# An attention kernel whose score products use half of TensorE's rows each, with two rings of PSUM banks

### What does this kernel compute?

```python
q = jnp.transpose(zt_prev + pos_enc(C, Tq, zt_prev.dtype)[None], (0, 2, 1))
kv = jnp.transpose(za + pos_enc(C, Tk, za.dtype)[None], (0, 2, 1))
q = layer_norm(q, ln_q_g, ln_q_b)
kv = layer_norm(kv, ln_kv_g, ln_kv_b)
Q = split(q @ Wq)
K = split(kv @ Wk)
V = split(kv @ Wv)
attn = jnp.einsum('bhqd,bhkd->bhqk', Q, K) / math.sqrt(DH)
ctx = jnp.einsum('bhqk,bhkd->bhqd', jax.nn.softmax(attn, axis=-1), V)
ctx = jnp.transpose(ctx, (0, 2, 1, 3)).reshape(B, Tq, C)
y = ctx @ Wo
r = y + q
h = layer_norm(r, ffn_ln_g, ffn_ln_b)
h = jax.nn.gelu(h @ W1 + b1, approximate=False) @ W2 + b2
out = h + r
```

### What does the change do?

The product of the two rests is dropped from the scores, so a head needs 48 rows and two for its maxima; two heads share the 128 partitions, one in each half. `scores` reads the half `j % 2`, and the `max_scores` that follows it the other half. PSUM is shared out anew: a ring of four banks that ScalarE empties (scores, transposes, projections, values), a ring of three that VectorE empties (`max_scores`, transposed maxima, output projection), and one for `prob_value`; the tables `A_AT` and `D_AT` say at which step and head a product is made. ScalarE now copies projections out whole; the splits into rounded part and rest, the normalisation of both inputs and the scaling of the context go to GpSimd. VectorE splits the maxima before they are transposed, a step earlier than before. `place_max` becomes two DMAs and is issued from the queue of SyncE, in order with all other copies, instead of ScalarE's. The copy of the normalised queries goes through DRAM, inputs are loaded three batches ahead, and the feed-forward weights are loaded and split at the start.

The core of the diff:

```diff
--- before.py
+++ after.py
...
-TERMS = 4
-REST = TERMS * D
-MROW = P - 2
+TERMS = 3
+HALF = P // 2
+MROW = TERMS * D
...
-    LEAD = KC + 2
-    STACK = TERMS * DMA
-    SCALE = float(D) ** -0.5
-
-
+    LEAD = KC + 3
...
+    A_AT = {(0, 0): ("t_out", 1, "k", 0), (0, 1): ("v", 0, 2), (0, 2): ("t_out", 1, "k", 1), (0, 3): ("v", 0, 3),
+            (1, 1): ("t_out", 1, "q", 0), (1, 3): ("t_out", 1, "q", 1),
+            (2, 3): ("proj", 1, "k", 0), (3, 3): ("proj", 1, "q", 0),
+            (4, 1): ("proj", 1, "k", 1), (4, 3): ("proj", 1, "q", 1),
+            (6, 1): ("t_in", 2, "k", 0), (6, 3): ("t_in", 2, "k", 1),
+            (7, 1): ("t_in", 2, "q", 0), (7, 3): ("t_in", 2, "q", 1),
+            (14, 3): ("v", 1, 0), (15, 3): ("v", 1, 1)}
+    D_AT = {(1, 1): ("max", 0, 1), (5, 1): ("max", 0, 2), (9, 1): ("max", 0, 3), (13, 1): ("max", 1, 0),
+            (10, 3): ("wo", -1, 0), (12, 1): ("wo", -1, 1), (14, 3): None, (15, 3): None}
+    A_BANKS, D_BANKS = 4, 3
...
+    def ring(order, banks):
+        number, bank, before, count = {}, {}, {}, [0]
+        for slot, tile in enumerate(order):
+            if tile is not None:
+                number[tile], bank[tile] = count[-1], slot % banks
+                before[tile] = count[slot - banks + 1] if slot >= banks else 0
+            count.append(count[-1] + (tile is not None))
+        return number, bank, before, count[-1]
...
-        stacks = sb("stacks", [P, NG, 2, PAIR, CT, T], F32R)
+        stacks = sb("stacks", [P, NG, 2, PAIR, T], F32R)
...
-                    for i in range(PAIR):
-                        rows = slice((g * PAIR + i) * D, (g * PAIR + i + 1) * D)
-                        for kp in range(2):
-                            for qp in range(2):
-                                to = (2 * kp + qp) * D
-                                sp.dma_start(stacks[to:to + D, g, :, i, :, :].bitcast(F32),
-                                             parts[rows, kp:qp + 3:qp + 2 - kp, :, :].bitcast(F32)
-                                             ).then_inc(stacked[PAIR * g + i], DMA)
+                    for n in "kq":
+                        wait_apart(sp, kq_lo[n], b * CT + CT)
+                    if not zero(b):
+                        wait_apart(sp, a_made, a_upto("sc", b - 1, (g + 1) * KC - 1, HG - 1))
+                    else:
+                        sp.wait_ge(cleared, CT)
+                    for h in range(CT):
+                        rows = slice((g * CT + h) * D, (g * CT + h + 1) * D)
+                        for term, (kp, qp) in enumerate(((0, 0), (0, 1), (1, 0))):
+                            to = h * HALF + term * D
+                            sp.dma_start(stacks[to:to + D, g, :, :, :].bitcast(F32),
+                                         parts[rows, kp:qp + 3:qp + 2 - kp, :, :].bitcast(F32)
+                                         ).then_inc(stacked[g], DMA)
+
+                def place_max(b, g):
+                    wait_apart(sp, d_taken, d_upto("max", b, g))
+                    for part in range(2):
+                        sp.dma_start(stacks[MROW + part:P:HALF, g, 1, :, :].bitcast(F32),
+                                     m_both[part * HG * KC:(part + 1) * HG * KC, :].bitcast(F32)
+                                     ).then_inc(m_placed[g], DMA)
...
+                    place_max(b, 1)
+                    if not first:
                         load_ctx(b - 1)
-                    if load_more:
-                        load(b + 2, "k")
-                        load(b + 2, "q")
-                    if not first:
                         spread_inverse(b - 1)
                     store_pv(b, 0)
+                    place_max(b, 2)
                     if not last:
                         fill_stack(b + 1, 0)
+                    if not first:
+                        load_q(b - 1)
+                    if load_more:
+                        load(b + 3, "k")
+                        load(b + 3, "q")
                     store_pv(b, 1)
                     if not last:
                         fill_stack(b + 1, 1)
+                    place_max(b, 3)
+                    if not last:
                         fill_stack(b + 1, 2)
                     if not first:
                         store_r(b - 1)
-                    keep_q(b)
+                    store_pv(b, 2)
                     if not last:
-                        save_q(b + 1)
-                    store_pv(b, 2)
+                        place_max(b + 1, 0)
...
+                def ln_split(b, n):
+                    last_read = ("v", b - 1, KC - 1) if n == "k" else ("proj", b - 1, "q", CT - 1)
+                    wait_apart(pool, a_made, a_upto(*last_read))
+                    for t in range(CT):
+                        wait_apart(pool, a_taken, a_upto("t_out", b, n, t))
+                        pool.tensor_copy(ln_parts[n][:, 0, t, :], ln[n][:, t, :]).then_inc(ln_hi[n], 1)
+                    for t in range(CT):
+                        wait_apart(pool, ln_hi[n], b * CT + t + 1)
+                        pool.tensor_tensor(ln_parts[n][:, 1, t, :], ln[n][:, t, :],
+                                           ln_parts[n][:, 0, t, :].bitcast(F32), ALU.subtract
+                                           ).then_inc(ln_lo[n], 1)
+
+                def kq_split(b):
+                    for g in range(NG):
+                        wait_apart(pool, stacked[g], b * STACK)
+                    for t in range(CT):
+                        for n in "kq":
+                            wait_apart(pool, a_taken, a_upto("proj", b, n, t))
+                            pool.tensor_copy(hi[n][:, t, :], full[n][:, t, :]).then_inc(kq_hi[n], 1)
+                        for n in "kq":
+                            wait_apart(pool, kq_hi[n], b * CT + t + 1)
+                            pool.tensor_tensor(lo[n][:, t, :], full[n][:, t, :], hi[n][:, t, :].bitcast(F32),
+                                               ALU.subtract).then_inc(kq_lo[n], 1)
...
+                    ln_split(b + 1, "k")
+                    ln_split(b + 1, "q")
+                    kq_split(b + 1)
+                    if first:
+                        split_ffw_weights()
+                    else:
+                        ctx_split(b - 1)
+                    if tokens_more:
+                        tokens(b + 2)
+                    if load_more:
+                        add_pos(b + 3, "k")
+                        add_pos(b + 3, "q")
...
+                    act.activation(probs[:, s % 2, j, :], a_tile("sc", b, s, j)[:, :], ACT.Exp, scale=SCALE
+                                   ).then_inc(a_taken, 1)
...
-                def place_max(b, g):
-
-                    act.wait_ge(mlo_done, b * NG + g + 1)
-                    act.dma_start(stacks[MROW:MROW + 2, g, 1, :, :, :].bitcast(F32),
-                                 m_both[:, :].bitcast(F32)).then_inc(m_placed[g], DMA)
...
+                    dve.wait_ge(d_made, d_upto("mx", b, q, j))
+                    dve.tensor_reduce(neg_max[:, g % 2, column(j ^ 1, c):column(j ^ 1, c) + 1],
+                                      d_tile("mx", b, q, j)[:, :], AX_X, ALU.max, negate=True
+                                      ).then_inc(d_taken, 1)
...
+                def split_max(b, g):
+                    dve.wait_ge(d_taken, d_upto("mx", b, g * KC + KC - 1, HG - 1))
+                    if not (zero(b) and g < 2):
+                        dve.wait_ge(d_made, d_upto("max", b, g - 2) if g >= 2 else d_upto("max", b - 1, g + 2))
+                    dve.tensor_copy(max_parts[:, g % 2, 0, :], neg_max[:, g % 2, :]).then_inc(mx_hi, 1)
+                    dve.wait_ge(mx_hi, b * NG + g + 1)
+                    dve.tensor_tensor(max_parts[:, g % 2, 1, :], neg_max[:, g % 2, :],
+                                      max_parts[:, g % 2, 0, :].bitcast(F32), ALU.subtract
+                                      ).then_inc(mx_lo, 1)
...
+                    dve.tensor_copy(m_both[:, :], d_tile("max", b, g)[0:2 * HG * KC, 0:P]).then_inc(d_taken, 1)
...
+                    ps = room_d("mx", b, q, j)
+                    rows = slice((j ^ 1) % CT * HALF, (j ^ 1) % CT * HALF + MROW)
+                    k_rows, q_rows = (stacks[rows, g, n, j // CT, :] for n in (0, 1))
+                    pe.matmul(ps[:, :], q_rows[:, c * P:(c + 1) * P], k_rows,
+                              start=True, stop=True).then_inc(d_made, 1)
...
-                    k_rows, q_rows = (stacks[:, g, n, j // CT, j % CT, :] for n in (0, 1))
-                    pe.matmul(sc_ps[j % 2][:, :], k_rows[:, c * P:(c + 1) * P], q_rows,
-                              start=True, stop=True).then_inc(sc_made, 1)
-
-                def prob_value(b, s, first=False):
-
+                        pe.wait_ge(m_placed[g], (b + 1) * 2 * DMA)
+                    ps = room_a("sc", b, s, j)
+                    rows = slice(j % CT * HALF, j % CT * HALF + MROW + 2)
```

(110 more changed lines are left out.)

808 lines of the change are left out of this document (297 added, 511 removed).

### What did one profiled run look like?

How to read it: one execution, slowest core, us unless ns; L and a number is a source line. 1 busy time by engine, 2 the same in 40 slices (tenths; PEclk the granted TensorE clock), 3 DMA queues, 4 the chain that set the end, 5 groups by cost and what they waited for, 6 DMA issues and landing times.

```text
span 1406.6 us, 25182 instructions
## 1 busy us (share of the span) xinstructions
PE 1304.9 (93%) x6656; PEld 794.6 (56%) x6656; DVE 997.4 (71%) x2010; ACT 903.2 (64%) x1670; POOL 376.7 (27%) x316
## 2 busy tenths in 40 slices
PE   5599998999898998999999999999998998899998
PEld 4355554555555554546465555555555444688887
DVE  3677776887676777778777877778686664666664
ACT  4176666675666666667676757676766567567664
POOL 7322222222222232323232323232221003222221
PEclk9699999999999999999999999999999999999999
DMA  4928583858484848484858584858484852222221
GB/s 114 138 52 142 115 144 91 150 110 151 104 144 100 150 88 147 107 149 108 150 115 154 108 158 96 158 112 156 104 151 83 153 127 85 76 90 75 75 89 60
DMA packets 80272, 164.54 MB, mean 117 GB/s; under 512 B 18801, under 2 KB 22385, under 8 KB 80241
## 3 DMA queue, kind: packets, MB, share of 16 engines
q1 hardware_dynamic: 75072, 162.06, 57.7%
q10 hardware_dynamic: 5168, 2.11, 0.6%
HBM read 45.10 MB, written 34.08 MB: 56 GB/s over the span
## 4 chain that ended last, share of the span: by engine, by line
PE 71%; DMA 14%; SPq 5%; issue 3%; DVE 3%; ACT 2%; ACTq 1%; POOL 0%; DVEq 0%; POOLq 0%
PE sc_ps L1090 16%; PE pv_ps L1101 14%; PE mx_ps L1077 13%; DMA stacks<-m_both 10%; SPq L267 4%; DMA stacks<-parts 3%; PE t_ps L1021 3%; PE xc_ps L1047 3%; PE t_ps L1002 2%; PE pv_ps L1157 2%; PE sc_ps L1136 2%; PE xc_ps L1157 2%; PE mx_ps L1136 2%; PE xc_ps L1198 2%; PE t_ps L1026 2%
## 5 line engine op out<-in xcount | busy, mean ns | idle before, releaser
L775 DVE TENSOR_REDUCE neg_max<-mx_ps 128x1 f32<-128x512 f32 x1012 | 656.8, 683 | 284.1 <-PE mx_ps L1077 281.5
L584 ACT ACTIVATE probs<-sc_ps 128x512 f32<-128x512 f32 x1024 | 589.6, 601 | 403.7 <-PE sc_ps L1090 400.2
L1090 PE MATMUL sc_ps<-stacks 128*128 128x512 f32 x1024 | 452.5, 443 | 53.9 <-DMA stacks<-m_both 49.8
L1077 PE MATMUL mx_ps<-stacks 126*128 126x512 f32 x1012 | 418.3, 414 | 15.5 <-DMA stacks<-parts 13.8
L1090 PEld LDWEIGHTS sc_ps<-stacks 128*128 128x128 f32 x1024 | 196.3, 192 | 271.5 <-ACT probs L584 154.9
L1101 PE MATMUL pv_ps<-probs,v_ones 128*32 128x512 f32 x2048 | 278.8, 617 | 0.9 <-ACT probs L584 0.9
L1077 PEld LDWEIGHTS mx_ps<-stacks 126*128 126x128 f32 x1012 | 195.6, 193 | 67.7 <-DVE neg_max L775 26.9
L433 POOL TENSOR_TENSOR ctx_parts<-ctx_raw,ctx_parts 128x512 fp32r<-128x512 f32 x32 | 41.5, 1297 | 407.9 <-ACT ctx_parts L562 407.9
L1101 PEld LDWEIGHTS pv_ps<-probs,v_ones 128*32 128x32 f32 x2048 | 40.6, 108 | 89.0 <-issue 64.8
L425 POOL TENSOR_TENSOR ln_parts_k<-ln_k,ln_parts_k 128x512 fp32r<-128x512 f32 x32 | 41.6, 1301 | 150.0 <-ACT ln_parts_k L558 150.0
L418 POOL TENSOR_SCALAR tok_k<-tok_k,mv_k,rstd_k 128x256 f32<-128x256 f32 x60 | 73.0, 1227 | 2.7 <-POOL rstd_k L412 2.7
(11 more groups left out here) (116 smaller groups left out, 1580.0 us busy)
## 6 DMA issues: line engine op xcount, KB each, us to landing
stacks<-parts SPq DMA_DIRECT2D x512, 128.0 KB, 4.7
ctx_scratch<-pv_sb SPq DMA_DIRECT2D x64, 256.0 KB, 4.9
kv_in<-in_ctx_dram SPq DMA_DIRECT2D x16, 512.0 KB, 6.4
x_in<-in_x_dram SPq DMA_DIRECT2D x16, 512.0 KB, 7.2
q_mid<-ln_q SPq DMA_DIRECT2D x16, 512.0 KB, 2.9
q_res<-q_mid SPq DMA_DIRECT2D x16, 512.0 KB, 4.9
ctx_raw<-ctx_scratch SPq DMA_DIRECT2D x32, 256.0 KB
inv_sum<-inv_scratch SPq DMA_DIRECT2D x32, 256.0 KB
```

The source lines that it names most:

```text
L584: act.activation(probs[:, s % 2, j, :], sc_ps[j % 2][:, :], ACT.Exp, scale=SCALE).then_inc(exp_done, 1)
L775: dve.tensor_reduce(neg_max[:, g % 2, 0, j * KC + c:j * KC + c + 1], source[:, :], AX_X, ALU.max, negate=True).then_inc(mx_done, 1)
L1077: pe.matmul(target[:, :], q_rows[:, c * P:(c + 1) * P], k_rows, start=True, stop=True).then_inc(mx_made, 1)
L1090: pe.matmul(sc_ps[j % 2][:, :], k_rows[:, c * P:(c + 1) * P], q_rows, start=True, stop=True).then_inc(sc_made, 1)
```

### How long did it take before?

| what | value |
|---|---|
| time, median of 3 launches | 1398.45 us (1394.38 to 1408.65) |
| the profiled launch: time, span | 1408.47 us, 1406.6 us |
| PE (TensorE) busy | 1304.9 us, 93% |
| DVE (VectorE) busy | 997.4 us, 71% |
| ACT (ScalarE) busy | 903.2 us, 64% |
| POOL (GpSimd) busy | 376.7 us, 27% |
| packets of the main DMA queue, share of 16 engines' span | 57.7% |
| granted TensorE clock, mean (1.00 is full) | 0.975 |

### Did it help?

The kernel now needs 4.9% more time.

The kernel after took 1465.09 us (median of 4 launches, 1458.9 to 1474.04), the kernel before 1398.49 us beside it: a ratio of 1.0487, 95% interval 1.044 to 1.0534. It is slower, where 1190 us had been predicted. The profiled launch spans 1469.2 us at a mean granted clock of 0.874; before, 1406.6 us at 0.975.

The account below looks back on a forecast made before the run. TensorE was taken to bound the attention loop: 66 us a batch falls to about 50, plus 7 of gaps makes 57; 13 x 16 = 208 us go, so 1398 - 208 = 1190 us, range 1110 to 1290.

Parts of the forecast that it names:

- strongest way to a slower time: Attention loop: halves do not overlap and maxima queue behind fills and stores; about 1475 us; slower by over 1% given 0.08.
- Its other half: Score and maxima products in the slower case: the halves do not overlap, so TensorE keeps its 66 us a batch.
- 1475 us: Whole kernel in the slower case: 1398 + 128 = 1526 us, less some 50 us for lifted work.
- lifted work: Slower case: work taken off engines, such as VectorE's subtractions and normalisations and ScalarE's roundings, gives back some 50 us.
- The chance given to a slower time: Whole kernel: slower by over 1% had 0.08, within 1% 0.04, faster by over 1% 0.88.
- the 5.3 us in which the copies of a stack land: Stack fills in the loop: land 5.3 us after last issue, behind GpSimd's longer splits; one ground for 7 us of gaps.
- if pairs overlap fully, 64 x 0.24 = 15 us a batch go: Score and maxima products in the loop: half-row neighbours run together, taking TensorE from 66 to about 50 us a batch.
- 7 us of gaps: Attention loop: 7 us a batch added for balanced engines and late stack fills, making 57 us a batch.
- TensorE bounds the loop: Attention loop before the change: TensorE busy 263 of 280 us in four batches, with reductions and exps waiting on it.
- the loads of VectorE and ScalarE: Attention loop, per batch: VectorE loses some 4 of 52 us, ScalarE some 4 of 46.5; GpSimd doubles from 20 to about 40.
- the part behind the loop stays within 10 us: Feed-forward and start, outside the attention loop: their time stays within 10 us of before.

### Why was the prediction wrong?

**The main cause of the slower time is the move of the copies of the maxima to the one queue of SyncE.** With this part alone put back into ScalarE's queue, the kernel took 1396.75 us instead of 1465.09 (before: 1398.49). Behind copies of stacks and stores, the copies of the maxima come late: in one batch they landed 8.1 and 8.5 us after their issue (5.9 to 6.2 us in ScalarE's queue, at three places), and one was issued 2.6 us after the maxima were ready. TensorE is idle for them 70.9 us in all (49.8 before), twice in most batches, about 3.1 and 2.0 us. The idle time itself is not all of it: behind the two waits TensorE's clock was granted at half for 13.7 and 6.8 us. Over the launch the mean clock fell from 0.975 to 0.874, as if 370 us had passed at half clock, where it was 2 x 0.025 x 1406.6 = 70 us. Putting the copies back took only 11 us off TensorE's waits for copies (a wait for the next batch's first stack came in their place), but 142 us off the time at half clock, which by an estimate cost 57 us (at half clock 50 products ran in a time in which 84 had run: 40%), and 77 us off the span. The same 6656 products kept TensorE busy 1321.6 us with the move and 1257.8 us without it. Filling the waits with useless products, which brought the clock in the loop from 0.88 to 0.96 (420 to 700 us), made the kernel 21.5 us faster than without them.

**The prediction saw that mechanism, but as the unlikely case.** Its strongest way to a slower time had the maxima queued behind fills and stores, each of 64 groups waiting 2 us more: 128 us. It was right in kind; the runs give 68 us, from two of four groups a batch, and, by the estimate above, mostly through the clock. Its other half, that halves would not overlap, was wrong, so that its 1475 us came near the measured 1465 is luck: it took 128 us for the waits, where the move cost 68, and 50 us back for lifted work, where the rest of the rebuild, with its own new wait, gave back nothing. The chance given to a slower time, 0.08, was too low: the copies' new place in the queue was plain in the diff, and the 5.3 us in which the copies of a stack land were in the sum, but the delay of the maxima was not.

**The step that failed: "if pairs overlap fully, 64 x 0.24 = 15 us a batch go", so that TensorE falls from 66 to 50 us a batch.** It weighs more than the waits: with those for copies taken away and the transposes of the maxima a step later (which changes the numbers computed) the kernel still took 1347.5 us, some 157 us over the forecast. The pairs do overlap: a score product and the next product for the maxima start together (at 684.75 and 684.76 us in one pair), and a pair takes 0.23 us instead of 0.46. The Trainium skill, "TensorE: Matmul & The Clock Gate", section "Part 3: Packing small matmuls — row/col tiling", says that products in different row groups run concurrently, starting some 4 ns apart; the trace agrees, to the 0.01 us in which it is read. But without any wait over 1.5 us, and at full clock, a batch took 64.2 us with halves (one batch alone stayed at full clock) and 66.0 us when every product took all rows, with TensorE busy 61.9 and 65.3 us: 1.8 us of time and 3.4 of work go, not 15. The pairs are interleaved with products on all rows. There are 22 such blocks a batch (projections, transposes, values, output projection) and 16 of value products (eight products each, in 32 columns per head), at 37 places. At each place one pair takes 0.43 us instead of 0.24 and so gains next to nothing; and a whole-row block itself takes some 0.2 us more (six products 1.56 us against 1.39). An estimate from these rows: 37 x 0.19 + 22 x 0.2 = 11.4 of the 15 us, which leaves some 4; 3.4 were measured. The Trainium skill, "TensorEngine Tiling (Array Packing)", section "Key Properties", says that "Changing tiling mode (not just tile) drains the TensorE"; the trace agrees in that each change costs about 0.2 us. The forecast counted the pairs, and not what stands between them. VectorE also sets the pace of part of each batch: in the loop without waits it was busy 4.7 to 5.0 of 5 us ahead of each of 14 falls of the clock, and there, as far as this shows, shorter pairs save no time.

**The clock had no term in the sum.** The forecast took TensorE from 66 to 50 us a batch, added 7 us of gaps, and came to 57. The kernel after takes 73 us a batch. TensorE is idle for 7 of them, 5 in the two waits, so the 7 us of gaps were right. It is busy for 66 (253.6 us in 3.84 batches), as long as before: some 8 of them are an estimate of what 20 us at half clock cost (40%, from 50 products in a time in which 84 had run), and 58 are left for the work that was to take 50 (a rough figure: at full clock, in the loop without waits, it was 61.9). That a gap costs again by the slow clock behind it, and that halved products make this worse, was missing. With all products on all rows and the waits left in, the kernel took 1434.07 us (one launch), 31 us less than with halves: after a wait of 2.2 us the clock was at half for 3.4 us, against 6.8 us after 2.0 us with halves.

**Why the rest of the rebuild brings so little.** With the maxima back in ScalarE's queue the kernel has the time of the one before, at a ratio of 1.0004 (0.9975 to 1.0032). Its own new wait is the next batch's first stack: GpSimd, which now does the splits, is done late, the six copies take 8.2 us to issue, and TensorE waits 62.6 us for stacks in the launch. With this wait and the one for the maxima taken away (which changes the numbers computed), it took 1352.82 us with halves and 1345.94 with all rows; with the transposes of the maxima a step later, 1347.5 and 1337.49. So in a loop without waits the rebuild is worth 3 to 4%, and whole rows do better than halves.

**What was right.** TensorE bounds the loop, and the loads of VectorE and ScalarE came out near the forecast: per batch (280 / 73 = 3.84 batches in 420 to 700 us) 47 and 45 us, forecast 48 and 42.5; GpSimd had 32, forecast 40. That the part behind the loop stays within 10 us was wrong: 17 us. There TensorE waits 6.3 us for GpSimd, which now scales, rounds and splits the last context alone (VectorE scaled it and ScalarE rounded it before), and 24 us run at half clock, where 9 did; this is read from the traces and was not tried by itself.

**What stays open.** Why halved products fall to half clock more readily was not settled. The low stretches lie at the same steps of most batches, the tenth and eleventh, where VectorE's work slows the pairs; but there TensorE was busy only 4.1 to 4.3 of 5 us in most batches with all rows too, and the clock held. No run changed only VectorE's work. Nor was it tried why the copies of the maxima take 2 us longer to land in SyncE's queue. The move of the copies was tried with halves alone; how it would do with all rows was not tried.

### What carries over to other kernels?

A small copy that a bounding engine waits for should not be queued behind large ones, even if another engine seems relieved by the move: follow each wait of the bounding engine back to its queue, and see what stands ahead there. Price a gap in front of TensorE with the granted clock of the stretch behind it, and not by its length alone. Before halving products so that they run in pairs, count how often pairs and whole-row products take turns, since each change gives back what a pair gains.

### What did the hardware show that was not expected?

- The clock fell to half with no long idle time of TensorE: with halved products and no waits for copies it was granted at 0.50 from 1035 to 1038 us of the launch, after 5 us in which TensorE was busy 4.69 us and VectorE 4.93, at the step where most other batches showed it too. With all rows, in the same arrangement, the clock in the loop was 1.00 (420 to 700 us), with halves 0.96.
- A change between products on half the rows and on all of them costs about 0.2 us on TensorE, and a pair beside the change gains next to nothing by its overlap (0.43 us against 0.23; two products on all rows take 0.46).
- VectorE's two operations on 128x16 elements that split the maxima took 0.93 and 1.19 us at one place (568.05 and 569.01 us, halves without waits), where the first of them took 0.17 at another; GpSimd was busy 2.21 of the 2.30 us there. In all 24 cases of that launch in which one of these operations took over 0.3 us, it ended 0.02 to 0.04 us after an operation of GpSimd did. The cause was not tried.
